# Row maxima of two key chunks in one reduction for the first and the last prefetched head pair, own additions behind the negation, and a longer run of filler matmuls at the start

## The chip, the cores and the metric

The kernel runs on all 8 cores of one Trainium2 chip. Each core takes 256 of the 2048 query rows and works alone; nothing passes between the cores. The metric is the device time of one execution, which is that of the slowest core. A core has five engines that run side by side and wait for each other through semaphores: TensorE (PE, matrix products into the PSUM memory, which has eight banks), VectorE (DVE), ScalarE (ACT), GpSimd (POOL), and the queues that start DMA transfers (SP among them).

## What is computed

Two layers, each a gated cross attention over 1601 context rows and a gated feed-forward part. The change lies in the attention of the second layer and in the first microseconds of the program. Cut to what matters:

```
def _L1_xattn_ref(query, key, value, w_q, w_k, w_v, w_o):
    HIDDEN = 256
    HEADS = 16
    HEAD_DIM = 64
...
    q = (query @ w_q).reshape(B, Q, HEADS, HEAD_DIM).transpose(0, 2, 1, 3)
    k = (key @ w_k).reshape(B, Kl, HEADS, HEAD_DIM).transpose(0, 2, 1, 3)
    v = (value @ w_v).reshape(B, Kl, HEADS, HEAD_DIM).transpose(0, 2, 1, 3)
    scores = jnp.einsum('bhqd,bhkd->bhqk', q, k) * scale
    attn = jax.nn.softmax(scores, axis=-1)
    out = jnp.einsum('bhqk,bhkd->bhqd', attn, v)
    out = out.transpose(0, 2, 1, 3).reshape(B, Q, HEADS * HEAD_DIM)
    return out @ w_o
...
x = x + jnp.tanh(g_xattn[1]) * _L1_xattn_ref(_layernorm(x, axis=-1), ctx_1024, ctx_1024, L1_xattn_w_q, L1_xattn_w_k, L1_xattn_w_v, L1_xattn_w_o)
x = x + jnp.tanh(g_ffn[1]) * _L1_ffn_ref(_layernorm(x, axis=-1), L1_ffn_router_w, L1_ffn_w1, L1_ffn_w2)
```

## The kernel before, in words

The second layer's attention runs over eight pairs of heads, n = 0 to 7, and in each pair over 13 key tiles, u = 0 to 12 (`attention1` of every engine). In one step u the TensorE makes the scores of a tile (`score`), ScalarE turns them into exponentials (`exponent`, L709), and two or three steps later the TensorE multiplies them with the values (`weigh`, L1481). The order of the work on each engine is written out by hand, and an engine works strictly in that order.

The softmax needs each row's maximum beforehand. It is worked out one pair ahead: while pair n runs, the scores of pair n + 1 are made a second time, in high parts alone, as 16 chunks of 400 or 401 keys (2 heads, 2 query tiles, 4 chunks each). `chunk` (L1245, out `banks`, in `R,QA` or `U,QA`) makes one chunk into one of two banks, MBANK, in turn; `chunk_max` (VectorE, L951) reduces it. `L1.plan` says at which steps: 2, 2, 1, 1, 1, 1, 1, 2, 2, 2, 1 chunks at u = 0 to 10. A chunk waits until the one two before it is reduced. After the last one VectorE takes the maximum over chunks with its sign turned (`negate_max`, L975, out `MS`), the TensorE turns it into a row at u = 11 (`turn_maxima`, in `IDH,MS`), ScalarE copies it (`max_row`, L675), and the first `score` of the next pair waits for that.

The denominators are sums of the exponentials over tiles: VectorE adds the first two tiles (`begin_sum`, L1014), POOL adds the others one by one (L579). For pairs 6 and 7, in `SHARED`, VectorE takes some tiles itself (`add_own`, L1043 and L1046, out `Z`). Keys, queries and values of the pairs from 3 on are projected while the pairs 1 to 5 run, through two further banks, FBANK; those of the pairs 0 to 2 before, through several banks. `queries1_low(2)` (VectorE, L944) takes the low part of pair 2's queries out of a bank at step 1 of pair 0. From pair 6 on nothing is projected, and ScalarE and VectorE convert the experts' weights in between (`expert_high`, L719).

At the program's start the TensorE has nothing to do until the first context chunk has come and been split. `keep_clock` lets it multiply an identity matrix 13 times (`WARM_START`, L1251) in that time. A line number that repeats, such as L1245, is that of a helper that records all tiled products.

Of the kernel before, what the change touches and what calls it, by code (L numbers as in the profile page):

```python
# [9 lines left out]
AX = mybir.AxisListType  # L10
# [84 lines left out]
def program(nc, a, out):  # L95
# [5 lines left out]
    with es:  # L101
# [164 lines left out]
        SHARED = {L1.iters - 2: (2, 4, 6, 8, 10, 11), L1.iters - 1: (2, 4, 6, 8, 10)}  # L266
# [54 lines left out]
        WARM_FIRST, WARM_SCORES, WARM_START, WARM_SPREAD, WARM_OUT, WARM_NORM, WARM_HIGH = 2, 5, 13, 4, (5, 1), 16, 3  # L321
# [38 lines left out]
        def fills(l, n):  # L360

            return l == 1 and AHEAD <= n + 2 < PAIRS

# [463 lines left out]
        def _(dve):  # L827
# [124 lines left out]

            def pair_max(n, k):

                h, qt, ch = maxima_of(n, k)
                if n and k == 0:
                    dve.wait_ge(m_neg[0], n)
                dve.wait_ge(mx_scored[0], L0.pairs * n + k + 1)
                nc.vector.tensor_reduce(MX0[:, h, qt, :, ch], BANKS[PLACE0["m", n, k]][:, :, 0:SPAN], axis=AX.X,  # L959
                                        op=ALU.max).then_inc(mx_reduced[0], 1)  # L960
# [124 lines left out]
            def attention1():  # L1085
                for n in range(L1.iters):
                    for u in range(KT):
                        for c in L1.plan[u] if n + 1 < L1.iters else ():
                            chunk_max(n + 1, c)

                        if u == 0 and n - 1 in SHARED:
                            add_own(n - 1, KT - 1)
                        if n == 0 and u == 1:
                            queries1_low(2)
                        if fills(1, n) and u - 1 in FSLOTS[:1 + NCH]:
                            step = FSLOTS.index(u - 1)
                            if step == 0:
                                queries1_low(n + 2)
                            else:
                                keys1_low(n + 2, step - 1)  # L1100
# [4 lines left out]
                        if n in SHARED and u - 1 in own_tiles(n):  # L1105
                            add_own(n, u - 1)
# [6 lines left out]
                        if u == L1.turn_at - 1 and n + 1 < L1.iters:  # L1113
                            negate_max(1, n + 1)
                add_own(L1.iters - 1, KT - 1)
# [121 lines left out]
        def _(pe):  # L1237
# [93 lines left out]
            def free_fill(p, step):  # L1331

                p, step = (p, step - 2) if step >= 2 else (p - 1, step - 2 + FSTEPS)
                if p < AHEAD:
# [5 lines left out]
                    pe.wait_ge(q1_lo, 2 * AHEAD)  # L1340
                    return
# [80 lines left out]
            def chunk(n, c):  # L1422
# [13 lines left out]
                last.then_inc(mx_scored[1], 1)  # L1436

# [145 lines left out]
            def attention1():  # L1583
                total = L1.iters * KT
                for n in range(L1.iters):
                    for u in range(KT):
# [9 lines left out]
                        for c in L1.plan[u] if n + 1 < L1.iters else ():  # L1596
                            chunk(n + 1, c)
# [281 lines left out]
```

## Time and profile before

| | us |
|---|---|
| median of 3 runs (lowest, highest) | 399.76 (399.67, 400.27) |
| the profiled execution's own time | 400.22 |
| its span on the slowest core, core 0 | 398.4 |
| spans of the 8 cores | 395.4 to 398.4 |
| TensorE busy on core 0 | 375.8 (94%) |
| VectorE, ScalarE, POOL busy | 297.1, 241.6, 167.4 |

The span goes from the first to the last instruction of a core; 1.8 us of the execution's time lie around it. The granted clock is the share of full speed that TensorE was given: 1.00 is 2.4 GHz, 0.50 is 1.2 GHz. A matmul's row lasts until its result has drained, some 0.17 us after the next could start, so a busy TensorE hides small waits.

### The profile page before, as it was taken

To read this page: it belongs to the slowest core of one execution; us is meant where nothing else is said; L and a number is where in the kernel's file an instruction comes from. 1 tells how busy PE (TensorE), PEld (TensorE's weight loads), DVE (VectorE), ACT (ScalarE), POOL (GpSimd) and SP (SyncE) were. 2 spreads that over 40 slices of the span, in tenths; PEclk is the share of its full clock that TensorE was granted. 3 is DMA by queue.
4 is the path that set the end of the run, shared out by engine and by line. 5 is a ranking of instruction groups with operands and counts; after the bars stand their busy time and mean duration, and the time that the engine had idled before them with its cause. 6 is when DMAs were issued, how large, how long until landed. Compare 5 with 4: busy or idle time off the path is not lost.

```text
span 398.4 us, 12134 instructions; the slowest of 8 cores (395.4 to 398.4 us)
## 1 busy us (share of the span) xinstructions
PE 375.8 (94%) x5194; PEld 277.0 (70%) x5194; DVE 297.1 (75%) x508; ACT 241.6 (61%) x455; POOL 167.4 (42%) x177
## 2 busy tenths in 40 slices
PE   5899999999999998799999999999999979999997
PEld 5556433333445865568888988989888768788886
DVE  8789897969666868879788787887878664447753
ACT  2643578896864438676677586675875655234442
POOL 6196000889004003287765637646476444100000
PEclk9899999999999989999999999999999989999999
DMA  6638443330001004103102131031310600000000
GB/s 170 175 78 160 109 131 110 105 109 3 2 2 44 2 10 138 41 2 107 45 5 104 45 107 44 3 108 44 107 33 14 212 0 4 2 0 2 2 0 28
DMA packets 15902, 23.99 MB, mean 60 GB/s; under 512 B 1995, under 2 KB 11276, under 8 KB 15848
## 3 DMA queue, kind: packets, MB, share of 16 engines
q1 hardware_dynamic: 14600, 22.40, 20.1%
q8 instruction: 41, 0.67, 0.7%
q0 software_dynamic: 832, 0.53, 0.6%
q10 hardware_dynamic: 416, 0.28, 0.3%
q14 instruction: 13, 0.11, 0.1%
HBM read 16.81 MB, written 0.26 MB: 43 GB/s over the span
## 4 chain that ended last, share of the span: by engine, by line
PE 75%; DVE 12%; ACT 6%; issue 3%; DMA 3%; SPq 1%; POOL 0%; ACTq 0%; DVEq 0%; POOLq 0%
PE banks L1245 48%; PE banks L1481 11%; PE banks L1418 4%; ACT PB L693 4%; DVE MX L951 3%; PE banks L1397 3%; PE banks L1372 3%; PE banks L1251 2%; DVE MX L959 2%; DMA U<-ctx_t 2%; PE banks L1520 1%; SPq L381 1%; DVE U L1029 1%; DVE WQ L1029 1%; PE banks L1375 1%
## 5 line engine op out<-in xcount | busy, mean ns | idle before, releaser
L579 POOL TENSOR_TENSOR ACC<-ACC,PB 128x512 f32<-128x512 f32 (+1 forms) x77 | 105.2, 1366 | 73.1 <-ACT PB L709 35.5
L951 DVE TENSOR_REDUCE MX<-banks 128x1 f32<-128x400 f32 (+1 forms) x128 | 69.1, 570 | 30.4 <-PE banks L1245 29.9
L709 ACT ACTIVATE PB<-banks 128x512 f32<-128x512 f32 (+1 forms) x104 | 61.1, 594 | 25.1 <-PE banks L1245 24.0
L959 DVE TENSOR_REDUCE MX<-banks 128x2 f32<-128x802 f32 x64 | 61.5, 990 | 10.8 <-PE banks L1372 5.9
L693 ACT ACTIVATE PB<-banks 128x512 f32<-128x512 f32 (+1 forms) x104 | 55.3, 596 | 15.4 <-PE banks L1397 11.7
L1481 PE MATMUL banks<-PB,R 128*64 128x256 f32 (+1 forms) x312 | 42.9, 387 | 0.0
L1245 PE MATMUL banks<-QA,R 128*64 128x256 f16 x312 | 40.6, 277 | 0.5 <-ACT PB L709 0.5
L1245 PE MATMUL banks<-QB,R 128*64 128x256 f16 x312 | 40.5, 276 | 0.0
L1245 PE MATMUL banks<-W1H,CTH 128*64 128x128 f16 (+2 forms) x338 | 37.1, 219 | 0.0
L1245 PE MATMUL banks<-W1H,CTL 128*64 128x128 f16 (+2 forms) x338 | 37.1, 219 | 0.0
L1245 PE MATMUL banks<-W1L,CTH 128*64 128x128 f16 (+2 forms) x338 | 37.1, 219 | 0.0
L1418 PE MATMUL banks<-PB,U 128*32 128x256 f32 (+1 forms) x416 | 33.0, 391 | 0.4 <-ACT PB L693 0.2
L1245 PE MATMUL banks<-R,QA 128*64 128x400 f16 (+3 forms) x176 | 30.4, 337 | 2.4 <-DVE QA L944 1.0
L933 DVE SCALAR_TENSOR_TENSOR R<-banks,R 64x400 f16<-64x400 f32 (+1 forms) x48 | 27.6, 575 | 4.2 <-ACT R L634 3.0
L1481 PEld LDWEIGHTS banks<-PB,R 128*64 128x64 f32 (+1 forms) x312 | 24.7, 139 | 4.6
L824 ACT ACTIVATE PB<-banks 128x512 f32<-128x512 f32 (+1 forms) x32 | 16.9, 604 | 17.7 <-PE banks L1245 17.7
L1245 PEld LDWEIGHTS banks<-W1H,CTH 128*64 128x64 f16 (+2 forms) x338 | 26.3, 107 | 1.1 <-issue 0.6
L1245 PEld LDWEIGHTS banks<-W1L,CTH 128*64 128x64 f16 (+2 forms) x338 | 26.3, 107 | 0.9
L1245 PEld LDWEIGHTS banks<-W1H,CTL 128*64 128x64 f16 (+2 forms) x338 | 26.3, 107 | 0.0
L634 ACT ACTIVATE R<-banks 64x400 f16<-64x400 f32 (+1 forms) x40 | 20.0, 500 | 9.6 <-PE banks L1245 9.1
L651 ACT ACTIVATE R<-banks 128x512 f32<-128x512 f32 (+1 forms) x24 | 12.1, 514 | 20.9 <-PE banks L1245 20.9
L1245 PEld LDWEIGHTS banks<-QB,R 128*64 128x64 f16 x312 | 21.5, 112 | 4.2
(199 smaller groups left out, 816.8 us busy)
## 6 DMA issues: line engine op xcount, KB each, us to landing
S<-w SPq DMA_DIRECT2D x14, 512.0 KB, 5.0
R<-R SPq DMA_DIRECT2D x12, 200.1 KB, 3.1
U<-W1H SPq DMA_DIRECT2D x12, 100.1 KB, 3.4
U<-ctx_t SPq DMA_DIRECT2D x3, 400.0 KB, 9.6
R<-wk SPq DMA_DIRECT2D x2, 512.0 KB, 3.8
R<-wv SPq DMA_DIRECT2D x2, 512.0 KB, 3.8
WQ<-wq SPq DMA_DIRECT2D x2, 512.0 KB, 3.9
WO<-wo SPq DMA_DIRECT2D x2, 512.0 KB, 3.9
```

What stands on the lines that cost most here:

```text
L579: nc.gpsimd.tensor_tensor(out=ACC[0:kr, n % 2, :], in0=ACC[0:kr, n % 2, :], in1=PB[0:kr, s % PR, :], op=ALU.add).then_inc(p_added, 1)
L634: nc.scalar.activation(KAB[s][rows, 0, j, c0:c0 + w], bank[rows, 0:w], ACT.Copy, scale=1 / WSCALE).then_inc(kv_hi, 1)
L651: nc.scalar.activation(V1[p % RING][0:kr, t0:t1, :], bank[0:kr, 0:(t1 - t0) * P].rearrange("p (t c) -> p t c", c=P), ACT.Copy, scale=1 / W ...
L693: nc.scalar.activation(PB[0:keys(t), s % PR, :], bank[0:keys(t), j, :], ACT.Exp, scale=L0.scale).then_inc(exp_done[0], 1)
L709: nc.scalar.activation(PB[0:kr, s % PR, :], SBANK[s % 2][0:kr, :], ACT.Exp, scale=L1.scale).then_inc(exp_done[1], 1)
L824: nc.scalar.activation(to[:, half], BANK[i % 4][:, :], ACT.Gelu, scale=1 / WSCALE).then_inc(done, 1)
L933: nc.vector.scalar_tensor_tensor(out=KAB[s][rows, 1, j, c0:c0 + w], in0=bank[rows, 0:w], scalar=1 / WSCALE, in1=KAB[s][rows, 0, j, c0:c0 + ...
L951: nc.vector.tensor_reduce(MX[:, i, qt, ch:ch + 1], MBANK[c % 2][:, 0:w], axis=AX.X, op=ALU.max).then_inc(mx_reduced[1], 1)
L959: nc.vector.tensor_reduce(MX0[:, h, qt, :, ch], BANKS[PLACE0["m", n, k]][:, :, 0:SPAN], axis=AX.X, op=ALU.max).then_inc(mx_reduced[0], 1)
L1245: last = mm(o[at:to], lhs[:, at:to], rhs, **flags)
L1418: last = mm(OBANK[rows, 0:TC], V0[0:kr, t, 4 * n + i, :], PB[0:kr, (s + j) % PR, TC * h:TC * h + TC], start=t == 0, stop=t == KT - 1)
L1481: last = mm(OBANK[rows, 0:TC], V1[n % RING][0:kr, t, rows], PB[0:kr, s % PR, TC * j:TC * j + TC], start=t == 0, stop=t == KT - 1)
```

## The change

For pairs 1 and 7 (`WIDE1`), whose maxima are made while pairs 0 and 6 run, two chunks are made into two neighbouring banks and reduced by one instruction. The banks are used in two sets of two in turn: MBANK's two, and FBANK's two, through which nothing is projected in pairs 0 and 6 any more. Every chunk is 401 columns wide, so neighbours overlap by one key. At step 1 the second set is used for the first time, and the TensorE waits there until the projections' results have been read out of it, the low parts of pair 2's queries among them; VectorE therefore takes `queries1_low(2)` ahead of its maxima at that step. The first projection step of pair 1 has a wait more, for pair 1's maxima (the lone added line in the diff). In pair 6, POOL gets seven tiles instead of six, and VectorE's three own additions stand behind the negation: tiles 7 and 9 right after it, 11 and 12 at the start of pair 7. At the program's start there are 25 fillers instead of 13.

```diff
-        SHARED = {L1.iters - 2: (2, 4, 6, 8, 10, 11), L1.iters - 1: (2, 4, 6, 8, 10)}
+        SHARED = {L1.iters - 2: (2, 3, 4, 5, 6, 8, 10), L1.iters - 1: (2, 4, 6, 8, 10)}
...
-        WARM_FIRST, WARM_SCORES, WARM_START, WARM_SPREAD, WARM_OUT, WARM_NORM, WARM_HIGH = 2, 5, 13, 4, (5, 1), 16, 3
+        WARM_FIRST, WARM_SCORES, WARM_START, WARM_SPREAD, WARM_OUT, WARM_NORM, WARM_HIGH = 2, 5, 25, 4, (5, 1), 16, 3
...
+        WIDE1 = (1, L1.iters - 1)
+        PAIR1 = (BANKS[0], BANKS[1])
...
+            def wide_max(n, k):
+                i, qt, ch = chunk_of(1, n, 2 * k)
+                dve.wait_ge(mx_scored[1], L1.chunks * n + 2 * k + 2)
+                nc.vector.tensor_reduce(MX[:, i, qt, ch:ch + 2], PAIR1[k % 2][:, :, 0:SPAN], axis=AX.X,
+                                        op=ALU.max).then_inc(mx_reduced[1], 2)
...
-                        for c in L1.plan[u] if n + 1 < L1.iters else ():
-                            chunk_max(n + 1, c)
-
-                        if u == 0 and n - 1 in SHARED:
-                            add_own(n - 1, KT - 1)
                         if n == 0 and u == 1:
                             queries1_low(2)
+                        for c in L1.plan[u] if n + 1 < L1.iters else ():
+                            if n + 1 not in WIDE1:
+                                chunk_max(n + 1, c)
+                            elif c % 2:
+                                wide_max(n + 1, c // 2)
+
+                        if u == 0 and n == L1.iters - 1:
+                            add_own(n - 1, KT - 2)
+                            add_own(n - 1, KT - 1)
...
-                        if n in SHARED and u - 1 in own_tiles(n):
+                        if n == L1.iters - 1 and u - 1 in own_tiles(n):
                             add_own(n, u - 1)
...
                         if u == L1.turn_at - 1 and n + 1 < L1.iters:
                             negate_max(1, n + 1)
+                            if n in SHARED:
+                                add_own(n, 9)
...
+                    pe.wait_ge(mx_reduced[1], 2 * L1.chunks)
...
+            def wide_chunks(n, k):
+                s = n % RING
+                if k == 0:
+                    pe.wait_ge(mx_reduced[1], L1.chunks * n)
...
+                elif k == 1:
+
+                    filled = max(n, AHEAD - 1)
+                    pe.wait_ge(kv_vout, NCH * (filled + 1))
+                    pe.wait_ge(q1_hi, 4 * filled + 4)
+                    pe.wait_ge(q1_lo, 2 * filled + 2)
+                else:
+                    pe.wait_ge(mx_reduced[1], L1.chunks * n + 2 * (k - 1))
+                for b in range(2):
+                    i, qt, ch = chunk_of(1, n, 2 * k + b)
+                    c0, at = ch * (C // NCH), TC * i + P * qt
+                    last = tiled(64, PAIR1[k % 2][:, b, 0:SPAN], QA[:, s, at:at + P], KAB[s][:, 0, i, c0:c0 + SPAN], start=True, stop=True)
+                last.then_inc(mx_scored[1], 2)
...
                         for c in L1.plan[u] if n + 1 < L1.iters else ():
-                            chunk(n + 1, c)
+                            if n + 1 not in WIDE1:
+                                chunk(n + 1, c)
+                            elif c % 2 == 0:
+                                wide_chunks(n + 1, c // 2)
```

VectorE's order from the end of pair 5 to the start of pair 7: `MX` are the maxima, `MS` the negation, `ACC<-PB` begins a sum, `Z` are the own additions, `OO` and `X` close the pair before. Before:

```order
L951 TENSOR_REDUCE MX<-banks 128x1 x3
L1043 TENSOR_TENSOR Z<-PB 128x512
L987 TENSOR_TENSOR OO<-banks,OO 128x256
L951 TENSOR_REDUCE MX<-banks 128x1 x4
L1046 TENSOR_TENSOR Z<-Z,PB 128x512
L1005 SCALAR_TENSOR_TENSOR X<-banks,GATE,X 128x512
L951 TENSOR_REDUCE MX<-banks 128x1 x3
L1046 TENSOR_TENSOR Z<-Z,PB 128x512
L975 TENSOR_REDUCE MS<-MX 128x2x2
L1046 TENSOR_TENSOR Z<-Z,PB 65x512
L1014 TENSOR_TENSOR ACC<-PB 128x512
```

Three own additions stand ahead of the negation, the last of them right ahead of it. The same place after the change:

```order
L959 TENSOR_REDUCE MX<-banks 128x2
L996 TENSOR_TENSOR OO<-banks,OO 128x256
L959 TENSOR_REDUCE MX<-banks 128x2 x2
L1014 SCALAR_TENSOR_TENSOR X<-banks,GATE,X 128x512
L959 TENSOR_REDUCE MX<-banks 128x2 x2
L984 TENSOR_REDUCE MS<-MX 128x2x2
L1052 TENSOR_TENSOR Z<-PB 128x512
L1055 TENSOR_TENSOR Z<-Z,PB 128x512
L1055 TENSOR_TENSOR Z<-Z,PB 65x512
L1023 TENSOR_TENSOR ACC<-PB 128x512
```

The negation follows the last maximum directly, and all own additions of pair 6 come after it. VectorE at the start of pair 0, where `QA` are the low parts of pair 2's queries; before:

```order
L951 TENSOR_REDUCE MX<-banks 128x1 x4
L944 TENSOR_TENSOR QA<-banks,QA 64x256 x2
L951 TENSOR_REDUCE MX<-banks 128x1
L1014 TENSOR_TENSOR ACC<-PB 128x512
L951 TENSOR_REDUCE MX<-banks 128x1 x11
```

The same place after:

```order
L959 TENSOR_REDUCE MX<-banks 128x2
L947 TENSOR_TENSOR QA<-banks,QA 64x256 x2
L959 TENSOR_REDUCE MX<-banks 128x2
L1023 TENSOR_TENSOR ACC<-PB 128x512
L959 TENSOR_REDUCE MX<-banks 128x2 x6
```

The queries' low parts have moved ahead of the second wide maximum, and 16 reductions have become 8.

## Rows read from the trace of the kernel before

**Rows 1.** Spans and mean granted TensorE clock of the cores.

```profile
core 0: 398.4 us, clock 0.987
core 1: 395.4 us, clock 0.996
...
core 6: 396.6 us, clock 0.991
```

**Rows 2.** Waits, TensorE, second attention onwards: us in total, times, longest.

```profile
PE banks L1245 <- DVE MS L975: 3.2, 3, 1.8
```

**Rows 3.** Timeline of TensorE, core 0, end of pair 6: start, length, work, [idle before].

```profile
322.43 0.28 PE L1245 MATMUL banks<-QB,R 128*64 128x256 f16 x2
324.49 0.24 PE L1245 MATMUL banks<-IDH,MS 128*64 128x128 f16 x1 [1.79 <-DVE MS L975]
```

**Rows 4.** Timeline of VectorE, core 0, the same place.

```profile
320.02 0.68 DVE L1046 TENSOR_TENSOR Z<-Z,PB 128x512 f32<-128x512 f32 x1
...
322.80 1.55 DVE L1046 TENSOR_TENSOR Z<-Z,PB 128x512 f32<-128x512 f32 x1
324.28 0.16 DVE L975 TENSOR_REDUCE MS<-MX 128x4 f16<-128x16 f32 x1
```

**Rows 5.** Timeline of POOL, core 0, the same place.

```profile
322.54 1.27 POOL L579 TENSOR_TENSOR ACC<-ACC,PB 128x512 f32<-128x512 f32 x1 [2.58 <-ACT PB L709]
```

**Rows 6.** Three stretches of core 0: busy by engine, then granted clock, DMA share, GB/s.

```profile
10.90:14.30 3.40, 2.88 (x9) 1.34 (x10) 3.29 (x8) 1.82 (x3) 0.00 (x0) 0.50 0.92 288
140.60:144.00 3.40, 3.40 (x11) 2.52 (x9) 1.51 (x3) 1.00 (x2) 0.00 (x0) 0.50 0.00 0
324.90:328.30 3.40, 3.40 (x28) 3.16 (x26) 0.53 (x1) 1.83 (x4) 0.58 (x1) 0.50 0.00 0
```

**Rows 7.** Timeline of TensorE, core 1, end of pair 6 and start of pair 7.

```profile
322.99 0.24 PE L1245 MATMUL banks<-IDH,MS 128*64 128x128 f16 x1 [1.79 <-DVE MS L975]
...
324.35 0.35 PE L1245 MATMUL banks<-QA,R 128*64 128x256 f16 x2
```

**Rows 8.** Timeline of ScalarE, core 0, end of pair 6.

```profile
322.36 1.05 ACT L719 ACTIVATE W1L<-U 128x1024 f16<-128x1024 f32 x1
323.30 0.59 ACT L709 ACTIVATE PB<-banks 128x512 f32<-128x512 f32 x1
324.83 0.77 ACT L675 ACTIVATE QB<-banks 1x256 f16<-1x256 f32 x2 [0.94 <-PE banks L1245]
```

**Rows 9.** Timeline of TensorE, core 0, pair 0.

```profile
164.12 0.51 PE L1245 MATMUL banks<-R,QA 128*64 128x401 f16 x4
...
165.20 0.84 PE L1245 MATMUL banks<-R,QA 128*64 128x400 f16 x4
...
167.15 0.30 PE L1245 MATMUL banks<-QA,R 128*64 128x256 f16 x2 [0.50 <-ACT PB L709]
...
177.87 0.24 PE L1245 MATMUL banks<-IDH,MS 128*64 128x128 f16 x1 [0.45 <-DVE MS L975]
```

**Rows 10.** Timeline of ScalarE, core 0, start of pair 0.

```profile
165.62 0.85 ACT L665 ACTIVATE QB<-QA 64x256 f16<-64x256 f16 x2
```

**Rows 11.** Timeline of VectorE, core 0, start of pair 0.

```profile
166.69 0.87 DVE L944 TENSOR_TENSOR QA<-banks,QA 64x256 f16<-64x256 f32 x2
```

**Rows 12.** Costliest groups: count | busy, mean ns of one | idle before, releaser.

```profile
L951 DVE TENSOR_REDUCE MX<-banks 128x1 f32<-128x400 f32 (+1 forms) x128 | 69.1, 570 | 30.4 <-PE banks L1245 29.9
...
L959 DVE TENSOR_REDUCE MX<-banks 128x2 f32<-128x802 f32 x64 | 61.5, 990 | 10.8 <-PE banks L1372 5.9
```

**Rows 13.** Timeline of TensorE, core 0, from the start to the first maxima, and one later run.

```profile
1.53 5.91 PE L1251 MATMUL banks<-IDF 128*128 128x128 f32 x26 [1.53 <-POOL IDF L466]
11.41 0.50 PE L1245 MATMUL banks<-CTH,S 128*128 128x401 f16 x1 [3.97 <-DVE CTL L891]
...
23.64 0.34 PE L1372 MATMUL banks<-U 55*128 55x401 f16 x2 [0.32 <-DMA U<-ACC]
...
348.08 3.84 PE L1251 MATMUL banks<-IDF 128*128 128x128 f32 x32
```

More of the change, by code:

```diff
@@ L1436, in chunk @@
                 last.then_inc(mx_scored[1], 1)
+            def wide_chunks(n, k):
+                s = n % RING
+                if k == 0:
+                    pe.wait_ge(mx_reduced[1], L1.chunks * n)
+                    pe.wait_ge(k_dup[s], 32 * (n // RING + 1))
+                    pe.wait_ge(q1_hi, 4 * n + 2)
+                    pe.wait_ge(q1_lo, 2 * n + 2)
+                elif k == 1:
[10 more added lines that the diff above has]
+                last.then_inc(mx_scored[1], 2)
             def turn_maxima(l, n):
```

## The prediction

> **What bounds the kernel now.** I read the spans of the cores first. Core 0 is the slowest with 398.4 us, core 1 needs 395.4, and the slower ones have the lower mean clock [rows 1]. So part of what sets the metric is time in which TensorE ran at half its clock, and that only on some cores. Next the waits of TensorE, which is busy 94% of the span: in the second attention it visibly waits for one thing, the negated maxima, three times, 3.2 us in all and 1.8 at the longest [rows 2]. Two of these places the change touches: the end of pair 6 [rows 3] and the end of pair 0 [rows 9].
>
> At the end of pair 6 the last score products start at 322.43 and take 0.11 to issue; the turning of the maxima starts at 324.49 [rows 3]. TensorE stands for 1.95 us, of which 0.17 is drain that the profile counts as busy. VectorE shows why: ahead of the negation it does an own addition from 322.80, which takes 1.55 where the one before took 0.68 [rows 4]. POOL was adding from 322.54 to 323.81 [rows 5]; the long addition ends 0.54 after that. What follows on core 0 is a stretch of 3.4 us in which the granted clock is 0.50, that is 1.2 GHz [rows 6]. On core 1 the same idle, 1.79, was not followed by one. Its price is read from the two cores: from the turning of the maxima to the end core 0 needs 398.4 - 324.49 = 73.9 us, core 1 395.4 - 322.99 = 72.4 [rows 1, 3, 7]. That is 1.5 us.
>
> Two more stretches on core 0 show 0.50: at 10.9, after TensorE sat idle for 3.97 us behind its fillers [rows 13], and at 140.6, between the layers [rows 6]. The change leaves the last one.
>
> **The wide maxima.** 32 reductions of 570 ns become 16 of 990 [rows 12], on VectorE 16 x (2 x 0.57 - 0.99) = 2.4 us less, half in either pair. That alone gives nothing where VectorE waits for TensorE. What TensorE gains is that it no longer waits for each reduction: four chunk products that issue back to back take 0.51, with such a wait in between 0.84 [rows 9], so one wait is up to 0.33. In pair 6 I count six of them, 0.2 to 0.3 each by the distance of the starts, 1.5 in all; in pair 0, behind its step 2, three, 0.75 in all. With two sets of two banks a chunk pair waits for the reduction two pairs back, a step or two earlier, and I find none of these waits left.
>
> **Pair 6, with the additions moved.** TensorE comes to the turning of the maxima at 322.54 - 1.5 = 321.05. The last pair of chunks is made at step 9; its reduction of 0.99 and the negation of 0.16 take some 1.5 with two hand-overs, and meanwhile TensorE has two values products and two scores to issue, 1.75. So this wait is about 0 to 0.2. The removed addition was not the whole of it, though: what is late next is ScalarE. Step 10's exponential can start at 320.65 (six waits less one of them, and a result's way of 0.2, than in the trace); behind it come a weight conversion, step 11's exponential and the two row copies, 0.59 + 1.05 + 0.59 + 0.77 = 3.0 by their rows, 2.7 by their starts, which overlap [rows 8]. The first score of pair 7 waits for the second copy and starts at 323.45. Before, it started 324.35 - 322.99 = 1.36 after the turning on a core at full clock [rows 7], which is 325.85 on core 0. **Gain 2.4**; with no benefit from wide maxima it would be 1.4, without ScalarE's wait 3.2.
>
> The additions cost nothing at their new place while they are done when the denominators want them, at step 3 of pair 7, about 3.05 after its first score (four scores of 0.44, three pairs of values products of 0.43), at 326.5. From 321.0 on VectorE needs 3 x 0.68 = 2.0 alone or 3 x 1.55 = 4.65 beside POOL [rows 4], until 325.7 at most. POOL's seventh tile ends ahead of that: from step 2 on it needs 7 x 1.27 = 8.9 [rows 5] of the 12 us left.
>
> The Trainium skill, "SBUF — State Buffer", section "Who interferes with whom", says that a VectorE instruction with two SBUF inputs and a GpSimd instruction that reads SBUF exclude each other for a whole instruction. The trace agrees: the addition of 1.55 lasts until 0.54 after POOL's end [rows 4, 5]. The rule speaks against giving POOL more tiles: an addition that is held for all of a POOL addition would take 1.27 + 0.68 = 1.95, three of them 5.85, to 326.85, 0.35 too late, and the sum below would be 394.4.
>
> **Pair 0.** Here the change adds a wait. The second set of banks is free once pair 2's queries are read out: ScalarE writes its last copies until 165.62 + 0.85 = 166.47 [rows 10], and VectorE's two low parts, 0.87 [rows 11], start once the first wide reduction is done, 164.65 + 0.99 = 165.64, and end at 166.55. So step 1's chunks start at 166.6 instead of 165.20 [rows 9]; TensorE stands from 164.90 on, 1.7 us. Nothing else is queued behind it but its own order. With two chunks (0.34), a score (0.44) and two chunks it comes to step 3's score at 167.7. Before, it stood there too, for ScalarE, until 167.15 [rows 9], with one chunk fewer done. So 0.55 later, 0.17 of it done ahead. From there to the turning of pair 1's maxima it took 177.87 - 167.15 = 10.72 [rows 9], of which 0.75 are waits in chunks and 0.45 + 0.17 the wait for the negation. Without these and without the chunk that is done, 167.7 + 10.72 - 1.37 - 0.17 = 176.9. **Gain 1.0**; VectorE's conversions and pair 2's maxima behind it move with it. Bounds: a loss of 0.4 if none of the later waits goes, a gain of 1.4 if the new wait were hidden.
>
> **The stretch of half clock behind pair 6** goes with its idle: **1.5** on the cores that had it, 0 on the others.
>
> **The fillers.** The 26 passes of 13 fillers take 5.91, 0.227 each; late in the program 32 take 3.84, 0.12 each [rows 13]: the first run is at half clock. 24 passes more take 24 x 0.12 = 2.9 if the clock has risen by then, 24 x 0.227 = 5.45 if not, so they end between 10.3 and 12.9. The first real product starts at 11.41 [rows 13]. In the first case they cost nothing, and with 1.1 of idle instead of 3.97 I expect the clock to hold; the products from 11.41 to 14.3 ran at 0.50 [rows 6], half of 2.9 is 1.45. In the second the products start 1.5 later at full clock, which is even. So 0 to **1.4** on core 0, and I take the upper end, because a run of 5.9 us lies behind; on a core whose fillers rise sooner and end sooner the idle is longer, and there I take nothing to 1.
>
> **The sum.** Core 0: 398.4 - 2.4 - 1.0 - 1.5 - 1.4 = 392.1. But then another core is the slowest: core 6, 396.6 [rows 1], had no half clock behind pair 6 and keeps 396.6 - 3.4 = 393.2, less 0.5, half of what the start may give it: 392.7. The profiled execution took 400.22, 1.8 more than its span, so 394.5 for a profiled one; the median of the runs, 399.76, is 0.46 under the profiled one, so **394.0**.
>
> **The rivals.**
> - The clock falls behind the new wait in pair 0: TensorE stands there for 1.7 us, nearly the 1.79 after which core 0 fell, and with chunks at 166.6 it has little to do before. For it: eight cores, any of which sets the metric. Against: most cores bore 1.79. Price 1.5, so 395.5. Chance 0.14.
> - The start gives nothing, as the clock falls on some core anyway or the first maxima wait for their DMA, for which TensorE stood 0.32 already [rows 13]. Core 0 then keeps 398.4 - 4.9 = 393.5 and the time is 394.9. Chance 0.15.
> - ScalarE takes over more of pair 6's gain than worked out, down to half: 1.2 more, 395.2. Chance 0.06. The held additions of the rule (394.4) change little and count with the forecast.
> - The change does not do what it says: TensorE's waits only move, to pair 7's first score and pair 0's step 1, and the stretch of half clock with them. 399 to 400, chance 0.03.
> - Slower: the fillers themselves. All 12 lie on the path if the first product's inputs are there when the 13th ends, at 7.44, and the clock stays low: 12 x 2 x 0.227 = 5.45 more, against 4.9 gained elsewhere, 400.3. It decides from the point where the inputs come before 12.9 - 4.9 = 8.0; they come at 11.41 [rows 13]. Chance 0.02.
>
> **How the numbers follow.** The forecast, 394.0, has 0.60, with 392.8 to 394.8 as its own spread (the start from 0 to 1.5, pair 6 from 1.9 to 3.2). The next three rivals lie at 394.9 to 395.5 and may meet. So 392.3 to 396.6 holds the time 8 times in 10 and a little more. What a measurement of this kernel can tell from no change is about 0.2%, 0.8 us. Faster by more than that: 0.95; within it 0.03; slower 0.02.
>
> **What would show it.** Pair 6: TensorE's idle ahead of the turning of the maxima under 0.3, a new one of about 1 ahead of pair 7's first score that ends with ScalarE's row copy, and no long own addition ahead of the negation. Pair 0: a wait of about 1.7 at step 1 that ends with VectorE's query low parts, and about none ahead of the turning. Clock: no 0.50 behind pair 6 on any core, one still between the layers on some. Start: fillers that end at about 10.3 on core 0, the first maxima some 1.4 sooner behind the first product. It would be wrong if the idle ahead of the turning stayed above 1, if a stretch of 0.50 showed behind 166, or if a wide reduction took well over 0.99.

## The result, and the profile after

The changed kernel takes 397.44 us (median of all six runs; the five undisturbed ones took 395.48 to 398.62), the kernel before 400.01: a ratio of 0.9931, with a 95% interval of [0.9911, 0.9951]. The forecast was 394.0 with a range to 396.6. So the kernel is faster, as forecast, but by 2.6 us instead of 6.0, and the time lies above the range. (Runs in which one die, a group of four cores, fell to a low clock for long are left out here and below; four kernels had hardly any other run, and of these only the cores of the other die are compared.)

Spans and mean granted clock of the changed kernel's cores, which answer to [rows 1]; the profiled execution took 397.56:

```profile
core 0: 392.6 us, clock 0.996
core 1: 391.9 us, clock 1.000
core 2: 393.5 us, clock 0.996
core 3: 391.3 us, clock 1.000
core 4: 392.3 us, clock 0.996
core 5: 395.7 us, clock 0.991
core 6: 391.3 us, clock 1.000
core 7: 394.1 us, clock 0.996
```

Two cores need 391.3, less than the forecast had for either core that it worked out. Core 5 needs 395.7, what it needed before, and sets the time.

**The walk through pairs 0 and 6 held.** Timeline of TensorE, core 3 after (start, length, work, [idle before]); it answers to [rows 3, 7, 9]:

```profile
164.06 0.53 PE L1260 MATMUL banks<-R,QA 128*64 128x401 f16 x4 [1.75 <-DVE QA L947]
...
174.27 0.22 PE L1260 MATMUL banks<-IDH,MS 128*64 128x128 f16 x1
...
176.04 0.30 PE L1260 MATMUL banks<-QA,R 128*64 128x256 f16 x2 [0.20 <-issue]
...
183.62 0.63 PE L1260 MATMUL banks<-ONES,ACC 128*64 128x1 f32 x16 [0.35 <-POOL ACC L582]
...
317.93 0.24 PE L1260 MATMUL banks<-IDH,MS 128*64 128x128 f16 x1
...
320.46 0.30 PE L1260 MATMUL banks<-QA,R 128*64 128x256 f16 x2 [0.93 <-ACT PB L712]
```

The idle of 1.79 ahead of pair 7's turning is gone, one of 0.93 (1.09 with the drain) stands ahead of its first score, the wait of 1.75 in pair 0 is there and the ones ahead of pair 1's turning are gone. Two small waits behind it are new: 0.20 at pair 1's first score, which starts 0.10 after ScalarE's second row copy ends at 175.94, and 0.35 at pair 0's denominators, for POOL. A wide reduction takes what it should (the page's group, which answers to the second line of [rows 12]), and no core shows 0.50 behind pair 6:

```profile
L959 DVE TENSOR_REDUCE MX<-banks 128x2 f32<-128x802 f32 x16 | 15.5, 989 | 6.3 <-PE banks L1260 6.2
```

**The start did so on six cores, and not on the slowest.** In this profile no core falls to half clock at the first products of the keys any more, and these end at 21.6 on nearly all cores. But then the first maxima wait. Timeline of TensorE, core 5 after and then core 4, which answers to the third line of [rows 13]; the last row of each is the first product of the values:

```profile
21.27 0.33 PE L1260 MATMUL banks<-CTH,S 128*128 128x400 f16 x1
23.96 0.35 PE L1388 MATMUL banks<-U 55*128 55x401 f16 x2 [2.36 <-DMA U<-ACC]
...
24.46 0.40 PE L1260 MATMUL banks<-S,CTH 128*32 128x256 f16 x8
```

```profile
21.91 0.35 PE L1388 MATMUL banks<-U 55*128 55x401 f16 x2 [0.31 <-DMA U<-ACC]
...
23.02 0.40 PE L1260 MATMUL banks<-S,CTH 128*32 128x256 f16 x8 [0.54 <-issue]
```

The chain that ended last, followed back on core 5 from the same place (start, length, what). Before:

```profile
17.98 5.10 PE banks L1245 x30
23.08 0.28 PE banks L1372 x2
...
23.57 0.92 issue
24.49 0.51 PE banks L1245 x11
```

After:

```profile
17.80 0.57 SPq L384
...
18.42 0.57 SPq L384
...
19.03 0.58 SPq L384
...
19.65 4.17 DMA U<-ACC
...
23.96 0.35 PE banks L1388 x2
```

Before, the keys' products ended last; after, it is SyncE's issues of the query rows and 4.17 us until the last of them lands. Before, the four issues began at 19.10, their transfers took 2.0 (median), and the last landed at 22.8, just ahead of the first maxima at 23.0. Now they are issued 1.3 sooner, and the last lands 1.0 later.

Two paths meet at the first product of the values. One is the landing, with the first maxima behind it. The other is the keys: by the kernel, that product also waits until VectorE has made the low parts of all keys. The profile names no releaser for it ("issue"), but on all eight cores before, the product starts 0.10 after the last low part ends (on core 5 that ends at 24.39). So before, the keys' path ended last on every core, and the values began at 24.05 to 25.55. After, it would let them begin at 23.0 to 23.2. They do so at 23.0 on four cores; on the other four the landing comes later, and they begin at 23.6 to 24.5. On core 5 that is 24.46, and before it was 24.49: the late landing took the whole gain of the fillers there, and no more.

What follows on core 5, and the same windows on core 3 (busy by engine, granted clock, DMA share, GB/s). Core 5:

```profile
25.80:29.20 3.40, 3.40 (x52) 1.73 (x52) 1.99 (x2) 0.38 (x1) 3.40 (x8) 0.50 0.68 152
...
141.90:145.30 3.40, 3.40 (x10) 2.57 (x9) 1.64 (x3) 1.00 (x2) 0.00 (x0) 0.50 0.00 0
```

Core 3:

```profile
25.80:29.20 3.40, 3.40 (x92) 2.09 (x84) 3.03 (x4) 1.15 (x3) 3.40 (x8) 1.00 0.72 146
...
141.90:145.30 3.40, 2.80 (x33) 2.04 (x31) 3.17 (x11) 2.58 (x5) 0.69 (x1) 1.00 0.00 0
```

Core 5's clock falls to 1.2 GHz behind the idle of 2.36, where the maxima run (core 7's too, behind 2.08; core 2's does not, behind 2.03), and again between the layers. From the first product of the values to the turning of the first maxima, every core of both profiles needs 17.45 at full clock; core 5 now needs 18.95. So this stretch costs 1.5. Last, a third transfer is late. ScalarE and then TensorE, core 5, pair 6:

```profile
316.40 1.06 ACT L722 ACTIVATE W1H<-S 128x1024 f16<-128x1024 f32 x1 [1.73 <-DMA S<-w]
```

```profile
318.00 0.30 PE L1260 MATMUL banks<-QA,R 128*64 128x256 f16 x2 [0.24 <-ACT PB L712]
```

A stage has nearly one length on every core, so turnings of maxima serve as milestones (starts of rows in the timelines, us):

| | before, core 5 | after, core 5 | after, core 3 |
|---|---|---|---|
| to the turning of the first layer's first maxima | 41.94 | 43.41 | 40.46 |
| to that of pair 0's | 119.22 | 120.21 | 119.18 |
| pair 0's to pair 2's | 41.09 | 40.66 | 40.65 |
| pair 2's to pair 7's | 121.04 | 118.09 | 117.63 |
| to the end | 72.4 | 73.4 | 73.4 |

The first line, core by core: the turning comes 0.7 to 2.4 sooner than before on six cores, 0.6 later on core 7 and 1.5 later on core 5. The metric sees only the slowest.

### The profile page after: what moved, and what is told of

It reads as the page before. It is cut to its first block, busy times and chain, and to the rows that moved or that the text cites. A ratio compares the mean times of both kernels' runs of the same rounds, so it can differ in the third digit from the quotient of the medians.

```text
span 395.7 us, 12185 instructions; the slowest of 8 cores (391.3 to 395.7 us)
## 1 busy us (share of the span) xinstructions
PE 374.4 (95%) x5218; PEld 277.4 (70%) x5218; DVE 293.7 (74%) x491; ACT 241.6 (61%) x455; POOL 168.6 (43%) x178
## 4 chain that ended last, share of the span: by engine, by line
PE 75%; DVE 9%; ACT 6%; issue 3%; POOL 3%; SPq 1%; DMA 1%; ACTq 0%; POOLq 0%; DVEq 0%
PE banks L1260 48%; PE banks L1518 10%; PE banks L1434 4%; ACT PB L696 4%; PE banks L1413 3%; POOL ACC L582 3%; PE banks L1388 3%; PE banks L1266 2%; DVE MX L968 2%; PE banks L1557 1%; DVE MX L954 1%; SPq L384 1%; DMA U<-ACC 1%; DVE IDP L1136 1%; PE banks L1391 1%
## 5 line engine op out<-in xcount | busy, mean ns | idle before, releaser
L954 DVE TENSOR_REDUCE MX<-banks 128x1 f32<-128x401 f32 (+1 forms) x96 | 51.8, 570 | 23.7 <-PE banks L1260 23.3
L1518 PE MATMUL banks<-PB,R 128*64 128x256 f32 (+1 forms) x312 | 41.9, 380 | 0.0
L1260 PE MATMUL banks<-QA,R 128*64 128x256 f16 x312 | 39.8, 273 | 1.4 <-ACT PB L712 1.2
L1260 PE MATMUL banks<-R,QA 128*64 128x401 f16 (+3 forms) x176 | 28.4, 334 | 3.1 <-DVE QA L947 2.8
L1518 PEld LDWEIGHTS banks<-PB,R 128*64 128x64 f32 (+1 forms) x312 | 23.8, 137 | 4.7
L1388 PE MATMUL banks<-U 55*128 55x401 f16 x128 | 21.2, 340 | 5.1 <-DMA U<-ACC 2.4
```

The costliest lines, as they stand in the source:

```text
L954: nc.vector.tensor_reduce(MX[:, i, qt, ch:ch + 1], MBANK[c % 2][:, 0:w], axis=AX.X, op=ALU.max).then_inc(mx_reduced[1], 1)
L1260: last = mm(o[at:to], lhs[:, at:to], rhs, **flags)
L1388: last = mm(banks[:, j, 0:SPAN], QP[rows, p, at], KP[rows, p, c0:c0 + SPAN], start=True, stop=ch > 0)
L1518: last = mm(OBANK[rows, 0:TC], V1[n % RING][0:kr, t, rows], PB[0:kr, s % PR, TC * j:TC * j + TC], start=t == 0, stop=t == KT - 1)
```

## The experiments

Theory 1: the start gives the metric nothing, as the query rows' transfers set the first maxima of the slowest core; there the longer run of fillers only moves the half clock from the keys to the maxima. Rival: the fillers give what the sum took, and pairs 0 and 6 gave less. Ratios are to the kernel before on the same chip.

**13 fillers, and 25 fillers alone.** `25` back to `13` in the changed kernel; and, in the kernel before:

```diff
-... WARM_START, ... = 2, 5, 13, ...
+... WARM_START, ... = 2, 5, 25, ...
```

> The changed kernel with 13 fillers again instead of 25; the maxima and the additions stay changed. Theory 1 (the first maxima wait for their DMA): the products of the keys run at half clock again and the first maxima start at 22.8 to 24.3 as before the change, with next to no idle ahead of them and no stretch of 0.50 behind 20 and ahead of 130; the gains of pairs 0 and 6 stay. Slowest core 393.1 to 393.5 (before: 398.4 less 4.9 on core 0, 396.6 less 3.4 on core 6), time 394.8 to 395.3, about 2 faster than the changed kernel. Rival (the fillers do give about 1, and pairs 0 and 6 gave less than worked out): 398.4, slower than the changed kernel.

> The kernel before with 25 fillers instead of 13, nothing else. Theory 1: the keys end 1 to 2 earlier, but the first maxima start at 21.9 to 23.9, when the query rows have landed; where that is late, the clock falls to 0.50 within 2 us behind the first maxima. The slowest core is one that falls there, between the layers or behind pair 6: time 399.5 to 401.5, no gain. Rival (the fillers are worth what the sum took, 1.0 to 1.4): 398.6 to 399.

With 13: 396.38, ratio 0.9919 [0.9906, 0.9932], runs within 0.8. That is above the 394.8 to 395.3 expected: in its profile the slowest core, 5, needs 394.5, as it has the stretch between the layers (1.0), loses 0.55 to the weights in pair 6, and pair 0 gave it 0.4 instead of 1.0. Fillers alone: 1.0012 [0.9995, 1.003], no gain of the metric; its slowest core waits for the transfers as above and has all three stretches of 0.50:

```profile
24.18 0.35 PE L1372 MATMUL banks<-U 55*128 55x401 f16 x2 [2.41 <-DMA U<-ACC]
```

```profile
25.70:29.10 3.40, 3.40 (x52) 1.80 (x54) 1.84 (x3) 0.63 (x2) 3.40 (x8) 0.50 0.68 149
141.80:145.20 3.40, 3.40 (x11) 2.39 (x9) 1.15 (x2) 1.01 (x2) 0.00 (x0) 0.50 0.00 0
326.10:329.50 3.40, 3.40 (x28) 3.16 (x27) 0.08 (x1) 1.45 (x4) 0.80 (x1) 0.50 0.02 5
```

The rival falls: all of the metric's gain comes from the pairs. (In this run's profile too, seven of eight cores turn the first maxima 1.0 to 2.5 sooner than in the profile before, and core 4 2.1 later.) The changed kernel with 25 and with 13 fillers was run once more on one chip, to see whether the fillers cost:

> The changed kernel as it is, beside the next run on one chip. Theory 1 (the 25 fillers gain nothing on the slowest core and cost where the clock falls at the first maxima): 396.8 to 397.8, 0.5 to 1.4 slower than with 13, with a wider spread of the runs. Rival (the fillers are neutral, the difference between 397.4 and 396.4 was the chip's): within 0.3 of the next run.

> The changed kernel with 13 fillers. Theory 1: 396.3 to 396.5 as before, spread under 1, and 0.5 to 1.4 faster than the changed kernel on the same chip. Rival: within 0.3 of it.

0.9934 [0.991, 0.9957] with 25 and 0.9925 [0.9908, 0.9943] with 13; undisturbed runs 396.6 to 397.6 and 396.3 to 396.8. The medians differ by 0.9, the intervals overlap: that the fillers cost is likely, not shown. Nor do they always keep the clock at the keys: in this second profile of the changed kernel core 3 has 0.50 there for 3.4 us from 11.2, and so do one to three cores in most later profiles with 25.

**The clock at the first maxima.** Five fillers, 1.15 us, behind the keys' last product:

```diff
+            pe.wait_ge(q0_hi, KC)
+            pe.wait_ge(q0_lo, KC)
+            keep_clock(EBANK, 5)
             pe.wait_ge(kconst_loaded, 32)
```

> The changed kernel with five fillers more, 1.15 us, between the last product of the keys and the first maxima. Theory 1, in its part on the clock: on cores whose transfers land late the fillers fill half of the idle of 2.1 to 2.4, no stretch of 0.50 follows at 24 to 26, and pair 1's maxima are turned at 42.5 instead of 43.4. Cores whose transfers land early pay up to 0.8. Slowest core 394.8, time 396.5. Rival (the late landing alone is the loss, the half clock costs nothing there): 397.4 as without them. The stretch between the layers stays in both.

Core 6 of this run starts its maxima at 24.05, later than core 5 above, and keeps its clock:

```profile
24.05 0.35 PE L1388 MATMUL banks<-U 55*128 55x401 f16 x2 [1.29 <-DMA U<-ACC]
```

```profile
24.00:27.40 3.40, 3.35 (x72) 2.08 (x76) 2.22 (x3) 0.77 (x2) 3.40 (x8) 1.00 0.56 120
```

It needs 17.94 from there to its turning, core 5 above 19.44: again 1.5 for the half clock. The whole gains nothing, 397.04, 0.993 [0.9907, 0.9953]: on core 4 the transfers landed so late (maxima at 25.20) that the clock fell all the same.

**Fewer bytes ahead of the query rows.** Key rows of the first pair first, the others behind the query rows:

```diff
-                load(KP[64 * j + MAXROW:64 * j + LOW, :, 0:C], a["key_rows"][j], kconst_loaded)
+            rows(slice(0, 2), kconst_loaded)
...
+            rows(slice(2, 2 * L0.iters), krest_loaded)
             load(BO[:, :], a["bo0"], bo_loaded)
```

> The changed kernel with the constant key rows loaded in two parts: those of the first head pair (88 KB) where all of them (350 KB) were loaded, the others behind the query rows of the first pair. Theory 1 in its part on the queue (what is loaded ahead of the query rows sets when they land): 262 KB less at the 270 GB/s of that stretch is 0.97 us, so the last landing ahead of the first maxima comes at 21.7 to 22.9 instead of 21.8 to 23.9, the idle is at most 1.4, and on most cores no 0.50 follows. Slowest core 392.8 to 394.7, time 394.6 to 396.5. Rival (each small transfer takes its 2 to 4 us for itself, or SyncE's issues at 0.59 each set it): landings unchanged, time 397.4.

396.23, 0.9914 [0.99, 0.9927]. The table of positions, `XTAB`, lands 9.1 after its issue instead of 11.9 (core 0), the first maxima start at 21.5 to 22.7 on all cores, and no core shows 0.50 there. So the queue ahead of them did set it: in all nine profiles with the rows in two parts the last query row takes 1.8 to 2.5 from issue to landing, in the six with 25 fillers and the rows at once 1.9 to 4.7. The two parts have a price, too: ahead of the second head pair's maxima TensorE then waits for transfers, 1.40 on core 2 of this run and 0.28 to 1.04 on one to six cores in seven of the other eight profiles; none of the eleven profiles with the rows at once shows this wait.

**Between the layers.** Four fillers while TensorE waits for the normalisation's result:

```diff
                     pe.wait_ge(osb_done[0], L0.iters)
+                    keep_clock(BANK[5], 4)
                     pe.wait_ge(xd_ready, 1)
```

> The changed kernel, key rows loaded at once, with the four fillers between the layers alone. Theory 1: the stretch between the layers goes on all cores, worth 1.0 to 1.2 where it was; the late transfers and the stretch at 24 to 26 stay, 2.9 on the cores that have them. Slowest core 394.3 to 394.7, time 396.1 to 396.6. Rival (the fall comes from the one-row products or from what follows): 397.4 with the stretch still there.

> The changed kernel with the key rows in two parts, as in the run with two parts, and four fillers (0.92 us) ahead of the turning of the second normalisation's result between the layers, where TensorE idles 0.91. Theory 1, with the clock as the second half of what is lost: no stretch of 0.50 at 24 to 26 and none at 138 to 143 on any core; the slowest core is one whose transfers land late, 391.3 to 393.3, time 393.4 to 395.2. Rival (the four products with one row each behind the idle are what lets the clock fall, not the idle): the stretch at 138 to 143 stays on three or four cores, time 396.2 as with two parts alone.

> The same kernel as the run with the rows in two parts and the fillers between the layers, timed once more. Theory 1: no 0.50 at 24 to 26 and none between the layers on any core; slowest core 392 to 393.5 from late transfers, time 393.8 to 395.2. Rival (the rows' share, 397.4 to 396.2, was all that can be had, the stretch between the layers is off the path of the slowest core): 396.2.

In the profiles the stretch is gone on every undisturbed core, and from the first layer's first maxima to pair 0's turning all need 119.1 to 119.2, where cores with the stretch needed 120.2. Alone: three runs of 395.7, 396.1 and 397.0, 0.9902 [0.987, 0.9933]; the median is where it was expected, but the time alone doesn't tell this kernel from the changed one (0.9931). With the rows in two parts: the undisturbed cores of the profile need 391.2 to 392.9, but those of the other runs up to 396.4; and the second time 0.9973 [0.9947, 0.9999], because five of seven runs took 397.9 to 400.9, above the 393.8 to 395.2 expected. None of these was profiled. Their granted clocks are on record: the slowest core has 0.991 or 0.987 in each, and 0.996 in the two short runs. In the profiles above, one stretch of 3.4 us at 0.50 makes 0.996, two make 0.991, three 0.987. So the long runs have two or three such stretches on their slowest core; where these lie, and why, stays open.

**The parts of the pairs.** Additions alone (`WIDE1 = ()`, 13 fillers), pair 1 narrow (`WIDE1 = (L1.iters - 1,)`):

> The changed kernel with 13 fillers and without wide maxima: only the own additions of pair 6 behind the negation and POOL's seventh tile are left. By the prediction's own step the moved additions are worth 1.4 without the wide maxima and 2.4 with them: from the turning of pair 2's maxima to the end a core needs 1.4 less than before (193.5 on core 3 before), pair 0 is as before, no stretch of 0.50 follows pair 6; time 396.9 to 397.5. Rival (the additions alone give the 2.4, the wide maxima nothing in pair 6): 396.3 to 396.6. Rival (ScalarE takes it all, so the wide maxima are not what is missing): 399.

> As the run with the rows in two parts and the fillers between the layers, but with pair 1's maxima one chunk at a time again (wide only for pair 7). Between the turnings of pair 1's first predecessor, pair 0, and of pair 2's maxima the traces show 41.0 before and 40.6 with the change. If that 0.4 is all that the wide maxima give in pair 0, this run is 0.4 slower than its base; by the prediction's term, 1.0, it is 1.0 slower.

By the milestones of undisturbed cores: additions alone take pair 2's to pair 7's turning from 121.0 to 119.4, and the end from 72.4 to between 72.7 and 72.9: 1.1 to 1.3 where 1.4 was worked out; the wide maxima add 1.1 to 1.3 to make 2.4. Pair 1 narrow needs 41.2 where wide needs 40.7: wide is worth 0.5 there, so 0.4 against before, not 1.0.

**POOL in pair 0.** Two tiles' addition moved to VectorE, first tiles 6 and 8, then 4 and 5 (shown):

```diff
-        SHARED = {L1.iters - 2: (2, 3, 4, 5, 6, 8, 10), ...}
+        SHARED = {0: (2, 3, 6, 7, 8, 9, 10, 11, 12), L1.iters - 2: (2, 3, 4, 5, 6, 8, 10), ...}
...
+                        if n in (0, L1.iters - 1) and u - 1 in own_tiles(n):
```

> As the run with the rows in two parts and the fillers between the layers, with tiles 6 and 8 of pair 0's denominators added by VectorE (one addition) instead of POOL. Theory 2 (POOL's eleven additions of pair 0, 17.0 us without a pause, set when its denominators start, and take over 0.5 of pair 0's gain): the wait of 0.5 ahead of pair 0's denominators goes, the stretch from the turning of pair 0's maxima to that of pair 2's is 40.1 instead of 40.6, the time 0.4 to 0.5 under its base. Rival (ScalarE's exponentials, 0.37 ahead of pair 1's first score, set that stretch): 40.6 as before, no change in time.

> As the run just named, with tiles 4 and 5 of pair 0 added by VectorE at step 6, where it makes no maxima and idles about 1.1, instead of by POOL. With tiles 6 and 8 the wait of 0.53 ahead of pair 0's denominators was gone, but the addition of 1.10 stood ahead of the last maxima and cost 0.94 ahead of their turning. Theory 2: here both are gone, from the turning of pair 0's maxima to that of pair 2's 40.1 to 40.3 instead of 40.6; time 0.3 to 0.5 under its base. Rival (VectorE has no free place there, the maxima of step 7 move): 40.6 or more, no gain.

The first repeats the fault that the change repaired: an addition right ahead of the last maxima (VectorE, then TensorE, core 4):

```profile
172.99 1.10 DVE L1057 TENSOR_TENSOR Z<-PB 128x512 f32<-128x512 f32 x1
174.02 0.98 DVE L964 TENSOR_REDUCE MX<-banks 128x2 f32<-128x802 f32 x1
```

```profile
175.26 0.24 PE L1265 MATMUL banks<-IDH,MS 128*64 128x128 f16 x1 [0.77 <-DVE MS L989]
```

POOL's wait was gone and the stage took 41.0. With the addition at step 6 it takes 40.40, just above the 40.1 to 40.3 expected, and the wait is gone too: POOL had taken 0.26 of pair 0's gain. 395.7, 0.9896 [0.9875, 0.9917], in five runs of which none was long. That this is so far ahead of its base, 0.9973, is not explained by 0.26; the base had its long runs.

**Does the half clock or the transfer set the start?** 13 fillers with the two last repairs, and once more the other kernel beside it:

> The changed kernel with 13 fillers, four fillers between the layers and tiles 4 and 5 of pair 0 added by VectorE; key rows loaded at once. Theory 1: the start costs what it did before the change, and what is taken off behind it all reaches the end: the stretch between the layers (1.0 to 1.1 where it was) and 0.3 in pair 0. Slowest core 393.2 to 393.8 (from 394.5 with 13 fillers), time 395.0 to 395.6. Rival (the late transfers and not the products at half clock set the first maxima, and only earlier transfers help): 396.0 to 396.4.

> The kernel of the run with tiles 4 and 5 of pair 0 shared, once more beside the three above: 25 fillers, key rows in two parts, fillers between the layers. It had 395.8. Theory 1: 395.4 to 396.0; with the transfers early the longer run of fillers costs nothing, and gains at most 0.3 against 13. Rival (the fillers are worth 1 once the transfers are early): 1 under the run with 13 fillers.

396.5, 0.9921 [0.9904, 0.9939]: nothing gained over 13 fillers alone, and the expected 395.0 to 395.6 missed. The slowest core, 1, is now one that is slow at the keys for twice as long (two windows of it below); with 13 fillers such cores had no stretch between the layers that could be taken away. It also loses 1.35 in pair 6 to the weights (next heading); core 3, slow at the keys for as long and without that loss, needs 393.8 instead of 394.7. So this run doesn't answer its question cleanly.

```profile
9.50:12.90 3.40, 2.20 (x7) 1.04 (x8) 2.62 (x8) 1.51 (x2) 1.28 (x1) 0.50 0.91 285
12.90:16.30 3.40, 3.40 (x13) 2.02 (x12) 2.00 (x3) 1.27 (x4) 0.00 (x0) 0.50 0.49 111
```

With 25 fillers and two parts: six runs of 394.7 to 395.7, four of 398.6 to 399.9, again with 0.991 or 0.987 on the slowest core; 0.993 [0.9896, 0.9963].

**The weights in pair 6.** On core 0 of that run ScalarE waits for expert 6's weights, step 6's exponential stands behind it, and TensorE with it:

```profile
313.73 1.06 ACT L727 ACTIVATE W1H<-S 128x1024 f16<-128x1024 f32 x1 [3.08 <-DMA S<-w]
```

```profile
315.32 0.30 PE L1265 MATMUL banks<-QA,R 128*64 128x256 f16 x2 [1.59 <-ACT PB L717]
```

Expert 6's first conversion at step 7, then also expert 7's behind the row copies, then the same with the key rows at once (the edit of the last two is shown):

```diff
-            return ((5, 9), (11, 12)) if e < NEXP - 1 else ((10, 12), (0, 1))
+            return (((7 if e == NEXP - 2 else 5), 9), (11, 12)) if e < NEXP - 1 else ((11, 12), (0, 1))
```

> The kernel with 25 fillers, key rows in two parts, fillers between the layers and pair 0 shared, and in pair 6 ScalarE's first conversion of expert 6's weights at step 7 instead of 5. Theory 3 (with pair 6 faster, this conversion waits up to 3.1 us for its weights on some cores, with step 6's exponential queued behind it, and TensorE stands up to 1.76 for that): no wait of TensorE over 0.3 at 311 to 318 on any core, the turning of pair 7's maxima 16.4 behind that of pair 6's on all cores (it was 16.4 to 18.3); time 394.5 to 395.5, with fewer runs at 398 to 400. Rival (those runs come from the start): the spread of the runs stays.

> As the run just named, and the first conversion of expert 7's weights at step 11 instead of 10, behind the copies of the maxima's rows. Theory (the wait of 1.09 ahead of pair 7's first score is the conversion of 1.05 that stands ahead of step 11's exponential and the row copies, as the prediction's walk has it): that wait falls to 0.1 to 0.3 and the end comes 0.8 to 1.0 sooner, 393.6 to 394.6. Rival (the two conversions behind it then hold pair 7's first exponentials, and TensorE waits there for as long): no gain.

> As the run just named, with the key rows loaded at once, as the changed kernel has them. Theory 1: the first maxima wait for late transfers on some cores, up to 2.4, with a stretch of 0.50 behind it, so 0.7 to 1.5 slower than the run just named and 394.8 to 396. Rival (the two parts of the rows bring the runs at 398 to 400): 394 to 395 with no such runs.

The first does what was expected: 117.65 between the two turnings on all eight cores (117.7 to 119.5 without), 395.6, 0.9908 [0.9878, 0.9938]; one run of 399.8 is left. The second moves the wait ahead of pair 7's first score two scores on (0.37 at 322.14 on core 2); from the turning to the end seven cores need 73.2 to 73.3 and core 2 73.4, where all needed 73.4 to 73.6, so 0.1 is gained of the 0.8 to 1.0 expected: 0.9903 [0.987, 0.9935]. Four of its seven runs took 397.5 to 400.6, the two longest of which the ratio leaves out. The third is the fastest kernel of the study: **394.48, 394.39 to 394.71 in four runs, 0.9863 [0.9848, 0.9878]**, faster than both kernels. Beside the second it speaks for the key rows in two parts as what brings the runs at 398 to 400, but four runs of one chip don't settle it, and no such run was profiled. It is also faster than its theory's 394.8 to 396: in its profile the first maxima wait 1.8 at most, and no core shows 0.50 behind them. Its slowest core needs 392.6, and that core still has 0.50 at the keys.

## Why the forecast was wrong

Point by point, in the order of the prediction:

- *The bound, pair 6.* Right. The removed addition, the new bound by ScalarE and the gain of 2.4 came out: 121.0 to 117.6 up to the turning, 1.0 given back behind it. That "ScalarE is late next" is shown by its moving: with the conversion out of the way the wait went two scores on. The three moved additions took 0.69 each. Elsewhere an addition did meet POOL: in pair 0 an addition of 0.69 took 1.10 and 1.26, longer by 0.4 and 0.6, and ended 0.55 after the end of POOL's addition both times, as the one of 1.55 before the change did by 0.54. That agrees with the rule of the Trainium skill ("SBUF — State Buffer", section "Who interferes with whom") that a VectorE instruction with two SBUF inputs and a GpSimd instruction that reads SBUF exclude each other. What the walk left out is a transfer: expert 6's weights, which pair 6's old pace had covered. Price 0.46 on core 5.
- *Pair 0, gain 1.0.* Mis-sized: 0.43. The wait at step 1 and the waits removed were right. Left out was what stands behind the turning: POOL's eleven additions, 17.0 us without a pause, whose end sets the denominators (0.26 of it), and ScalarE ahead of pair 1's first score.
- *The half clock behind pair 6.* Right, none on any core.
- *The fillers, "0 to 1.4 on core 0", of which the sum took 1.4 there and 0.5 on core 6.* This is the step that failed: the sum put the start at a gain on the slowest core, and no rival had it as a loss through the transfers. What it said of the fillers nearly held (they end at 8.9 to 10.1, on core 0 at 9.56 instead of 10.3; the clock holds at the keys; on core 5 the keys end 1.5 sooner), and on six cores the gain came, 0.7 to 2.4. The rival "the first maxima wait for their DMA" named what went wrong, but priced it as no gain. On core 5 the landing came 1.0 later than before and took the gain; the idle of 2.36 that it left was followed by the stretch at half clock, which cost 1.5. So core 5 turned its first maxima 1.47 later than before.
- *The slowest core.* "But then another core is the slowest: core 6." I gave it half of the start's gain, and it got 2.4 and needs 391.3. I gave no core a new stretch between the layers. Which core has one changes from run to run; core 5, which had none before, got one, at 1.0. Core 0, at 392.6, lies near its 392.1 by errors that in part cancel: the start gave it 1.7 instead of 1.4, pair 0 0.4 instead of 1.0.

The sum for core 5, by the prediction's terms (3.4 and 0.5 off 395.7): 391.8. Measured 395.7, 3.9 more: 2.0 from the start (1.47 lost instead of 0.5 gained), 1.0 between the layers, 0.6 in pair 0, 0.46 for the weights, which makes 4.0. The forecast had core 6 at 392.7 as the slowest, so 3.0 of this showed in the metric, and the rest of the 3.4 is mostly that the median lay 0.1 under the profiled execution and not 0.46.

## What to carry to other kernels

Before a gain on the engine that ends last is added up, follow every path to the place where they meet, and find who ended second there and when. On core 5 the transfers had landed only 0.2 ahead of the first maxima, but the values behind them waited 0.92 more for the keys; with the landing where it was, some 1.0 was to be had there (an estimate: from the landing at 22.8 it takes 0.1 to the first maxima and 0.5 on to the values, as after the change, so 23.4 instead of 24.49). What the forecast needed and did not ask is whether the landing would stay where it was. Fillers that keep the clock up buy nothing on a core where the next input is a transfer that lands later, and can move the slow stretch to where it counts. And with eight cores the time is a maximum: a gain on six of them did not show in it; price a clock stretch that some cores show on every core, and a repair only where it touches the core that is slowest afterwards.

## What the runs showed that was not expected

On three cores a transfer that was issued earlier landed later. All eight cores issue the last query row 0.7 to 2.2 sooner than before; it lands 0.3 to 1.0 later on cores 1, 5 and 7 and 0.1 to 2.4 sooner on the others. A neighbour may be part of it: in the changed kernel's trace the first maxima start at 22.51 and 23.09 on cores 0 and 1, 23.70 and 22.12 on 2 and 3, 21.91 and 23.96 on 4 and 5, 21.92 and 23.83 on 6 and 7. Three pairs hold one early and one late core, and each pair's sum lies between 45.6 and 45.9. The Trainium skill ("HBM Reference", section "Specifications (TRN2)") says that two cores share a memory's bandwidth, which would fit; but in other runs the sums differ by up to 3.0, and no run here took a neighbour away, so it is not shown.

Cores with the same idle at the same time part ways. TensorE, between the layers, core 3 and then core 4 of the changed kernel:

```profile
136.78 0.63 PE L1284 MATMUL banks<-IDF,Y 128*128 128x128 f32 x4 [0.91 <-DVE Y L879]
...
139.26 0.33 PE L1260 MATMUL banks<-CTH,W1L 128*128 128x400 f16 x1
```

```profile
136.79 0.63 PE L1284 MATMUL banks<-IDF,Y 128*128 128x128 f32 x4 [0.91 <-DVE Y L879]
...
139.30 0.54 PE L1260 MATMUL banks<-CTL,W1H 128*128 128x400 f16 x1
```

One keeps full speed, the other runs at 0.50 for 3.4 us from 138.9; four fillers in that idle, 0.92 us, spared every core from it.
